# Test-time-training layer: the masked copies of keys and queries move from GpSimd to ScalarE

## The chip, the cores and the metric

The kernel runs on one core of one Trainium2 chip. The metric is device time in microseconds for one execution of the whole program, the median of several runs. The profile is of one further execution on the same program. TensorE, VectorE, ScalarE and GpSimd are the four engines that compute; SyncE (SP) only starts transfers here.

## The reference, cut to what matters

The program is a chain of eight layers, `x = x + layer(layernorm(x))`. The change lies in the fifth, the attention part of layer 2, a test-time-training layer. It has 32 heads of 8 values and goes through the tokens in steps of 16. Each head carries a small weight `W1` (8x8) and a bias `b1` from step to step and corrects both by a gradient:

```python
def step(carry, x):
    W1_s, b1_s = carry
    xq, xk, xv, eta_mb = x
    Z1 = xk @ W1_s + b1_s
    grad = _ln_fused_l2_bwd(Z1, xv - xk, ln_w, ln_b)
    Attn1 = jnp.tril(xq @ xk.swapaxes(-1, -2))
    b1_bar = b1_s - jnp.tril(eta_mb) @ grad
    Z1_bar = xq @ W1_s - eta_mb * Attn1 @ grad + b1_bar
    last_eta = eta_mb[:, :, -1, :, None]
    W1_new = W1_s - (last_eta * xk).swapaxes(-1, -2) @ grad
    b1_new = b1_s - jnp.sum(last_eta * grad, axis=-2, keepdims=True)
    out = xq + _ln(Z1_bar, ln_w, ln_b)
```

In this program 2 x 1024 tokens are laid out as two sequences, so there are 64 such steps, each of which depends on the one before it.

## The kernel before, in words

The layer is the function `ttt2`. First it projects the normed input to keys and queries, `kT` and `qT`, with the 256 features on the partitions (two chunks of 128, `DC`) and the tokens along the row; `kT` and `qT` hold all 2048 tokens. VectorE copies them out of PSUM (line 2322). The token-side form of the keys, of the targets and of the learning rates is staged, written to DRAM and read back by SP's transfers as `packed`, in four spans of 16 steps.

Then comes the loop over 64 steps (`STEPS2`). Each engine runs its own instruction list, and semaphores alone order the engines. In step m:

- TensorE adds the last bias gradient (`bias_last`, line 2086), then computes `loss(m)` (line 2097): 16 matmuls whose stationary operand is `k_wide`, and whose moving operand is `wq`, which holds the weights and the masked queries `q_wide` side by side. It needs the masks (`k_ready`, `q_ready`) and the weights (`w_ready`). Behind the loss it does the bias update of the step before (line 2118), the outputs of the step before (lines 2134 and 2145, the latter ending in `out_done`), the bias base of the next step (line 2077), and last `update(m)` (line 2110), which needs VectorE's gradient `g` and GpSimd's `k_tok`, and adds into the weights in PSUM.
- ScalarE squares the loss (line 2224), takes the root of its sum (line 2227) and copies the bias (line 2231); the first copy of the bias (line 2219) stands ahead of the loop.
- VectorE copies the weights from PSUM with masks (lines 2345 and 2350), and then makes `g` from the loss in 18 operations, from `sumsq` (line 2357) over the reciprocal `rroot` (2366), `Zg` (2369) and the second `Gu` (2398) to `g` (2404). `Zg` is the product of `Zc` and `gain`, `Gu` that of `u_rate` and `sumGu`; all four lie in SBUF.
- GpSimd makes the masked operands. A head takes 8 of the 128 partitions, and the matmul needs, for each head, a copy of the keys in which only that head's partitions are left. `spread` (line 2003) multiplies the 16 tokens by a 0/1 mask with broadcast: for the keys by `row_head`, 8 copies, for the queries by `row_group`, 2 copies. It does this once for each of the two sequences, so there are four such products in a step: two of 128x256 for `k_wide`, two of 128x64 for `q_wide`. Then it makes `k_tok` (line 2024, two products of 128x256) from the token-side keys.

GpSimd's part of step m waits for the loss of step m - 2 (`z_done`) ahead of `k_wide`, which has two buffers, for the outputs of step m - 3 (`out_done`) ahead of `q_wide`, which has three, and for the update of step m - 2 (`upd_done`) ahead of `k_tok`, which has two. So it works two steps ahead of TensorE.

Of the kernel before, what the change touches and what calls it, by code (L numbers as in the profile page):

```python
# [18 lines left out]
ALU = mybir.AluOpType  # L19
ACT = mybir.ActivationFunctionType  # L20
# [3 lines left out]
B, S, D = 2, 1024, 256  # L24
# [3 lines left out]
DC = D // P  # L28
# [94 lines left out]
def spread_over(ap, axis, n):  # L123

    wide = ap.unsqueeze(axis)
    shape = list(wide.shape)
    shape[axis] = n
    return wide.to_broadcast(shape)
# [1628 lines left out]
TH, TD, MB = 32, 8, 16  # L1757
STEPS2 = S // MB
TG = TH // MB
# [19 lines left out]
def ttt2(core):  # L1779
# [13 lines left out]
    with ExitStack() as ctx:  # L1793
        def sb(name, shape, dt=F32):
            return core.sb(ctx, name, shape, dt)
# [27 lines left out]
        con = {k: sb("t2_" + k, list(v.shape)) for k, v in ttt_constants().items()}  # L1823
# [14 lines left out]
        kT = sb("t2_kT", [P, DC, TOK])  # L1838
        qT = sb("t2_qT", [P, DC, TOK])
# [4 lines left out]
        k_wide = sb("t2_k_wide", [P, 2, NB, 8, MB])  # L1844
        k_tok = sb("t2_k_tok", [P, 2, NB, P])
        wq = sb("t2_wq", [P, 3, NB, WQ])
        w_now, q_wide = wq[:, :, :, 0:TG * TD], wq[:, :, :, TG * TD:WQ]
# [17 lines left out]
        g = sb("t2_g", [P, 2, NGRP, TD])  # L1865
# [22 lines left out]
        proj_ready = core.sem("t2_proj_ready")  # L1888
# [8 lines left out]
        k_ready = core.sem("t2_k_ready")  # L1897
        q_ready = core.sem("t2_q_ready")
        z_done = core.sem("t2_z_done")
        upd_done = core.sem("t2_upd_done")  # L1900
        out_done = core.sem("t2_out_done")
# [61 lines left out]
        PROJ = DC * NCH  # L1963
        stages = [(kT, w_k), (qT, w_q)]

        def tokens(m):
            return [slice(b * S + m * MB, b * S + (m + 1) * MB) for b in range(B)]

        with nc.Block() as block:
# [20 lines left out]
            @block.gpsimd  # L1990
            def _(pool):
                pool.memset(eps8[:, :], TD * TT_EPS).then_inc(consts, 1)
                pool.memset(eps1[:, :], TT_EPS).then_inc(consts, 1)
                pool.memset(ones[:, :], 1.0 / D).then_inc(consts, 1)
                pool.iota(steps_of[:, :], [[1, MB]], base=1, channel_multiplier=0,
                          allow_small_or_imprecise_dtypes=True).then_inc(consts, 1)
                pool.wait_ge(w_in, 16 * len(loads))
                pool.wait_ge(proj_ready, 2 * PROJ)
                pool.wait_ge(prep, 16)

                def spread(out, src, mask, heads):

                    return pool.tensor_tensor(out, spread_over(src, 2, heads),  # L2003
                                              spread_over(spread_over(mask, 1, src.shape[1]), 3, MB), ALU.mult)

                for m in range(STEPS2):
                    p = m % 2
                    if m >= 2:
                        pool.wait_ge(z_done, m - 1)
                    for b, at in enumerate(tokens(m)):  # L2010
                        spread(k_wide[:, p, b * DC:(b + 1) * DC], kT[:, :, at], con["row_head"][:, :], 8).then_inc(k_ready, 1)
                    if m >= 3:
                        pool.wait_ge(out_done, m - 2)
                    for b, at in enumerate(tokens(m)):
                        spread(q_wide[:, m % 3, b * DC:(b + 1) * DC, :].rearrange("p a (g t) -> p a g t", g=TG), qT[:, :, at],
                               con["row_group"][:, 0::TD], TG).then_inc(q_ready, 1)

                    if m % SPAN == 0:
                        pool.wait_ge(pack_in[m // SPAN], 16 * B * 8)
                    if m >= 2:  # L2020
                        pool.wait_ge(upd_done, m)
                    for b in range(B):
                        own = packed[:, b, m, K_AT].rearrange("p (k e) -> p k e", e=TD)
                        pool.tensor_tensor(k_tok[:, p, b * DC:(b + 1) * DC, :].rearrange("p c (g h e) -> p (c g) h e", g=TG, h=8),  # L2024
                                           spread_over(own, 2, 8),
                                           spread_over(spread_over(head_w[:, :], 1, DC * TG), 3, TD),
                                           ALU.mult).then_inc(ktok_ready, 1)

            @block.tensor
            def _(pe):  # L2030
# [58 lines left out]

                def loss(m):  # L2090

                    pe.wait_ge(k_ready, B * (m + 1))
                    pe.wait_ge(q_ready, B * (m + 1))
                    pe.wait_ge(w_ready, m + 1)
                    for a in range(NB):
                        for k in range(2):
                            mm = pe.matmul(ps[k * HALF:(k + 1) * HALF, Z_BANKS[m % 2], a * WQ:(a + 1) * WQ],
                                           k_wide[:, m % 2, a, k * 4:(k + 1) * 4].rearrange("p h t -> p (h t)"),
                                           wq[:, m % 3, a, :], start=False, stop=a == NB - 1, skip_group_check=True)
                    mm.then_inc(z_done, 1)  # L2100
# [72 lines left out]
                for i in range(PROJ):  # L2173
                    c, ch = i % DC, i // DC
# [15 lines left out]
                for t in range(NT):  # L2190
# [3 lines left out]
                    at = slice(t * P, (t + 1) * P)  # L2194
# [8 lines left out]
            @block.scalar  # L2203
            def _(act):
                norm_scalar(act, n)
                act.wait_ge(w_in, 16 * len(loads))
                for i, t in enumerate(tile_order):
                    act.wait_ge(tok_done, i + 1)
                    if i >= STAGES:
                        act.wait_ge(pack_out[i % STAGES], 16 * (i // STAGES))  # L2210
                    act.activation(stage[:, i % STAGES, :, K_AT], ps[:, i % 2, 0:D].rearrange("p (h k) -> p h k", h=8),
                                   ACT.Copy).then_inc(k_staged, 1)
                    act.wait_ge(lr_raw_ready, i + 1)
                    act.activation(stage[:, i % STAGES, :, LR_AT], lr_raw[:, i % 2, :].rearrange("p (h k) -> p h k", h=8),
                                   ACT.Sigmoid).then_inc(lr_staged, 1)
                act.wait_ge(consts, 4)
                act.wait_ge(prep, 10)
                act.wait_ge(b_upd_done, 1)
                act.activation(b_now[:, 0, :], ps[0:8, B_BANK, 0:NGRP * TD], ACT.Copy).then_inc(b_ready, 1)
                for m in range(STEPS2):  # L2220
                    act.wait_ge(z_done, m + 1)
                    if m >= 1:
                        act.wait_ge(sumsq_ready, m)
                    act.activation(sq[:, :, :].rearrange("p (a g) e -> p a (g e)", g=TG), z_of[m % 2],
                                   ACT.Square).then_inc(sq_ready, 1)
                    act.wait_ge(sumsq_ready, m + 1)
                    act.activation(root[:, :], sumsq[:, :], ACT.Sqrt, bias=eps8[:, 0:1]).then_inc(root_ready, 1)
                    if 1 <= m < STEPS2 - 1:
                        act.wait_ge(b_upd_done, m + 1)
                        act.wait_ge(base_done, m)  # L2230
                        act.activation(b_now[:, m % 2, :], ps[0:8, B_BANK, 0:NGRP * TD], ACT.Copy).then_inc(b_ready, 1)
                act.wait_ge(zT_ready, STEPS2)
                for i in range(PROJ):
                    c, ch = i % DC, i // DC
                    act.activation(z2[:, c, ch * CH:(ch + 1) * CH], zT[:, c, ch * CH:(ch + 1) * CH],
                                   ACT.Square).then_inc(z2_ready, 1)
                for i in range(PROJ):
                    c, ch = i % DC, i // DC
                    act.wait_ge(var_done, i + 1)
                    act.activation(rstdT[:, c, ch * CH:(ch + 1) * CH], ps[:, i % 4, :], ACT.Sqrt,  # L2240
                                   bias=eps1[:, 0:1]).then_inc(std_ready, 1)
                for i in range(PROJ):
                    c, ch = i % DC, i // DC
                    act.wait_ge(centred, i + 1)
                    act.activation(z2[:, c, ch * CH:(ch + 1) * CH], zT[:, c, ch * CH:(ch + 1) * CH],
                                   ACT.Square).then_inc(y2_ready, 1)
                for t in range(NT):
                    act.wait_ge(o_done, t + 1)
                    act.activation(post_std[:, t:t + 1], ps[:, t % 4, D:D + 1], ACT.Sqrt,
                                   bias=eps1[:, 0:1]).then_inc(pstd_ready, 1)  # L2250
# [1076 lines left out]
```

## Time and profile before

| | us |
|---|---|
| median of three runs | 2518.86 (2513.8 to 2519.13) |
| the profiled execution | 2516.97 |
| its span, from the first to the last instruction | 2515.2 |
| TensorE matmuls busy | 1902.5 (76%) |
| VectorE busy | 1336.4 (53%) |
| GpSimd busy | 727.4 (29%) |
| ScalarE busy | 649.3 (26%) |
| GpSimd's `k_wide` products, 128 of 620 ns | 76.6 |
| GpSimd's `k_tok` products, 128 of 625 ns | 77.3 |
| GpSimd's `q_wide` products, 128 of 322 ns | 38.6 |

Times in the profile are microseconds from the start of the span. A row of the timeline has the start, the duration, the engine, the line of the program, the operation, what it writes and reads, and a count where several equal instructions were merged; a bracket at its end gives the idle time of the engine ahead of it and whose work ended it. The granted clock of TensorE is a share of 2.4 GHz. The busy shares are averages over eight layers with different limits; the loop of this layer runs from 1410 to 1804 us.

### The profile page before, as it was taken

The numbers are of one execution on the slowest core, as the hardware profiler recorded it, in microseconds if no ns is written. First come the engines' busy times: TensorE is split into PE (matmuls) and PEld (weight loads), VectorE is DVE, ScalarE is ACT, GpSimd is POOL, SyncE is SP. The second block draws the span as 40 slices with busy tenths as digits, with TensorE's granted clock in tenths as the row PEclk, the third lists the DMA queues.
The fourth block names the chain that finished last, engine by engine and source line by source line (L and its number), as shares of the span: only waits on it lengthen the run. The fifth ranks groups of instructions, "written<-read, shape, count | busy, mean of one in ns | idle before, by whom it ended". The sixth has DMA issues, their size and how long they took to land. (4 is left out here: it accounts for less than half of the span.)

```text
span 2515.2 us, 38183 instructions
## 1 busy us (share of the span) xinstructions
PE 1902.5 (76%) x14235; PEld 1333.9 (53%) x14235; DVE 1336.4 (53%) x3492; ACT 649.3 (26%) x1192; POOL 727.4 (29%) x1009
## 2 busy tenths in 40 slices
PE   4699999888992466646977888888757979965653
PEld 2344444566771156543666577777534636644442
DVE  4477666421224699994323577777774042254222
ACT  2155565222221433321102011110212112214220
POOL 4211111040005066631310344544200000017884
PEclk9799999888996799987988755555578975567997
DMA  3701110163212022210005200000000000064856
GB/s 104 149 3 52 23 30 2 60 230 128 66 58 70 27 80 71 76 51 0 1 21 108 44 2 2 2 2 2 1 6 30 1 11 0 1 190 118 192 95 153
DMA packets 113169, 142.17 MB, mean 57 GB/s; under 512 B 36663, under 2 KB 93532, under 8 KB 112988
## 3 DMA queue, kind: packets, MB, share of 16 engines
q1 hardware_dynamic: 95452, 110.36, 15.7%
q0 software_dynamic: 15360, 27.28, 5.3%
q8 instruction: 116, 1.90, 0.3%
q10 hardware_dynamic: 2176, 2.10, 0.3%
q14 instruction: 65, 0.53, 0.1%
HBM read 96.66 MB, written 43.02 MB: 56 GB/s over the span
## 5 line engine op out<-in xcount | busy, mean ns | idle before, releaser
L708 DVE TENSOR_REDUCE a_negmax<-ps 128x1 f32<-128x512 f32 (+3 forms) x384 | 207.4, 555 | 82.8 <-PE ps L539 37.6
L1359 POOL TENSOR_TENSOR s_drive<-s_size,s_b_wide 128x1024 f32<-128x1024 f32 x64 | 150.6, 2354 | 139.1 <-DVE s_h L1514 71.8
L674 ACT ACTIVATE a_prob<-ps 128x1024 f32<-128x1024 f32 (+1 forms) x192 | 155.4, 811 | 109.7 <-PE ps L569 71.3
L1414 PE MATMUL ps<-ident,s_part 128*128 128x128 f32 x1024 | 129.2, 280 | 65.8 <-DVE s_part L1522 65.8
L1414 PEld LDWEIGHTS ps<-ident,s_part 128*128 128x128 f32 x1024 | 123.1, 194 | 76.1 <-DVE s_part L1522 71.6
L97 PE MATMUL ps<-ident,xn 128*128 128x128 f32 x256 | 53.2, 377 | 128.8 <-DVE xn L84 127.3
L1514 DVE TENSOR_TENSOR_SCAN s_h<-ps,s_drive 128x1024 f32<-128x1024 f32 x64 | 146.5, 2290 | 2.6 <-POOL s_drive L1359 2.6
L536 PE MATMUL ps<-a_k_stack,a_q_stack 96*128 96x512 bf16 (+3 forms) x384 | 130.9, 344 | 4.6 <-DVE a_negmax L708 2.8
L1558 PE MATMUL ps<-xnT,f_w1T 128*128 128x512 f32 x256 | 115.6, 612 | 11.6 <-DVE f_w2T L2545 7.6
L1569 PE MATMUL ps<-f_w2T,f_hT 128*128 128x256 f32 x512 | 116.6, 386 | 5.2 <-DVE f_hT L1751 5.2
L2110 PE MATMUL ps<-t_g,t_k_tok 128*64 128x8 f32 x1024 | 65.8, 255 | 69.2 <-DVE t_g L2404 69.2
L97 PEld LDWEIGHTS ps<-ident,xn 128*128 128x128 f32 x256 | 41.2, 196 | 141.3 <-DVE xn L84 134.9
L1463 ACT ACTIVATE ps<-s_dt,s_a_neg 128x1024 f32<-128x1024 f32 x64 | 71.5, 1118 | 166.6 <-DVE s_h L1514 157.6
L2024 POOL TENSOR_TENSOR t_k_tok<-t_packed,t_head_w 128x256 f32<-128x256 f32 x128 | 77.3, 625 | 113.5 <-PE ps L2110 113.5
L2003 POOL TENSOR_TENSOR t_k_wide<-t_kT,t_row_head 128x256 f32<-128x256 f32 x128 | 76.6, 620 | 113.4 <-DVE t_qT L2322 95.3
L1569 PEld LDWEIGHTS ps<-f_w2T,f_hT 128*128 128x128 f32 x512 | 97.7, 193 | 20.9 <-DVE f_hT L1751 5.2
L2981 POOL DMA_INDIRECT acc_rows<-m_ye,m_row_i x64 | 100.7, 1573 | 23.8 <-issue 17.8
L565 PE MATMUL ps<-a_q_stack,a_k_stack 99*128 99x512 bf16 (+3 forms) x384 | 104.2, 333 | 0.8 <-ACT a_q_stack L661 0.7
L1192 DVE TENSOR_TENSOR m_h<-m_silu,ps 128x341 f32<-128x341 f32 x55 | 28.1, 511 | 142.2 <-ACT m_silu L1074 142.2
L2110 PEld LDWEIGHTS ps<-t_g,t_k_tok 128*64 128x64 f32 x1024 | 61.6, 221 | 79.2 <-issue 79.2
L582 PE MATMUL ps<-a_prob,a_v 128*17 128x256 f32 (+3 forms) x1536 | 100.0, 333 | 2.8 <-DVE a_o L717 2.3
L3173 DVE TENSOR_TENSOR m_hT<-m_silu,ps 96x128 f32<-96x128 f32 x64 | 18.1, 283 | 153.1 <-ACT m_silu L3100 153.1
(466 smaller groups left out, 4272.7 us busy)
## 6 DMA issues: line engine op xcount, KB each, us to landing
s_b_wide<-s_b_rows SPq DMA_DIRECT2D x32, 512.0 KB, 3.7
m_w_gu<-L_ffn_gate_up SPq DMA_DIRECT2D x64, 192.0 KB, 3.4
a_parts<-a_part SPq DMA_DIRECT2D x48, 128.0 KB, 2.0
a_q_stack<-a_parts SPq DMA_DIRECT2D x96, 64.0 KB, 2.9
a_k_stack<-a_parts SPq DMA_DIRECT2D x96, 64.0 KB, 3.0
m_w_d<-L_ffn_down SPq DMA_DIRECT2D x64, 96.0 KB, 3.8
m_w<-L_ffn_w13T SPq DMA_DIRECT2D x2, 2728.0 KB
m_xe_rows<-m_zeros SPq DMA_DIRECT2D x13, 384.0 KB, 6.0
```

Source lines behind the costliest of these rows:

```text
L536: mm = pe.matmul(ps[:, bank, 0:w], q_stack[0:SROWS, g % 2, j, b * S + qt * P:b * S + (qt + 1) * P], k_stack[0:SROWS, g % 2, j, b * S + h * ...
L565: mm = pe.matmul(ps[:, bank, q0:CH], k_stack[0:MROWS.stop, g % 2, j, b * S + kb * P:b * S + (kb + 1) * P], q_stack[0:MROWS.stop, g % 2, j, ...
L582: mm = pe.matmul(ps[32 * j:32 * j + VROW, O_BANK, at], v[:, b * TPB + kb, g * QUAD + j, :], prob[:, every % 2, j, at], start=kb + e == 0, ...
L674: act.activation(prob[:, s % 2, i % 2 * 2:i % 2 * 2 + 2, q0:CH], ps[:, bank:bank + 2, q0:CH], ACT.Exp).then_inc(exp_ready, 1)
L708: dve.tensor_reduce(negmax[:, g % 2, r, h, i:i + 1], ps[:, PIECE_BANK + every % 2, 0:w], AX.X, ALU.max, negate=True).then_inc(max_ready, 1)
L1359: pool.tensor_tensor(drive[:, s % 2, :], dtx[:, c, span(i)], b_wide[:, i % WIDE, :], ALU.mult).then_inc(drive_ready, 1)
L1414: mm = pe.matmul(y_at(t, s % DC), part[:, s % 2, t * P:(t + 1) * P], ident[:, :], start=False, stop=s % PER_B >= PER_B - DC, skip_group_ch ...
L1514: dve.tensor_tensor_scan(h[:, s % 2, :], wide(DECAY_BANK), drive[:, s % 2, :], 0.0, ALU.mult, ALU.add).then_inc(h_ready, 1)
L1558: mm = pe.matmul(f.ps[:, s % UP_BANKS, :], f.w1T[:, c, m * P:(m + 1) * P], f.xnT[:, c, ch * CH:(ch + 1) * CH], start=c == 0, stop=c == DC - 1)
L1569: mm = pe.matmul(f.ps[:, DOWN_BANK + d % 2, 0:D], f.hT[:, ch % 2, m, t * P:(t + 1) * P], f.w2T[:, m, :], start=m == 0, stop=m == FC - 1)
L2110: mm = pe.matmul(ps[k * HALF:(k + 1) * HALF, W_BANK, a * TD:(a + 1) * TD], k_tok[:, p, a, k * HALF:(k + 1) * HALF], g[:, p, a * TG + k, :] ...
L2981: pool.indirect_dma_start(out=acc_rows[a][:, :], out_offset=bass.IndirectOffsetOnAxis(row_i[:, j:j + 1], 0), in_=ye[:, j % YR, :], in_offs ...
```

## The change

GpSimd's four masked products of each step go, and with them its waits for the projections, for the loss and for the outputs. It keeps `k_tok`. ScalarE makes the same values by ten activations (`Copy`) in each step, with one column of the mask as the per-partition scale: eight for the keys, two for the queries, each over both sequences at once (128x64). The masks of steps 0 and 1 are made ahead of the first copy of the bias; those of step m + 2 at the end of ScalarE's part of step m. TensorE's two waits count ten activations instead of four products. Nothing else is changed.

```diff
@@ gpsimd
                 pool.wait_ge(w_in, 16 * len(loads))
-                pool.wait_ge(proj_ready, 2 * PROJ)
                 pool.wait_ge(prep, 16)
-
-                def spread(out, src, mask, heads):
-
-                    return pool.tensor_tensor(out, spread_over(src, 2, heads),
-                                              spread_over(spread_over(mask, 1, src.shape[1]), 3, MB), ALU.mult)
 
                 for m in range(STEPS2):
                     p = m % 2
-                    if m >= 2:
-                        pool.wait_ge(z_done, m - 1)
-                    for b, at in enumerate(tokens(m)):
-                        spread(k_wide[:, p, b * DC:(b + 1) * DC], kT[:, :, at], con["row_head"][:, :], 8).then_inc(k_ready, 1)
-                    if m >= 3:
-                        pool.wait_ge(out_done, m - 2)
-                    for b, at in enumerate(tokens(m)):
-                        spread(q_wide[:, m % 3, b * DC:(b + 1) * DC, :].rearrange("p a (g t) -> p a g t", g=TG), qT[:, :, at],
-                               con["row_group"][:, 0::TD], TG).then_inc(q_ready, 1)
-
                     if m % SPAN == 0:
                         pool.wait_ge(pack_in[m // SPAN], 16 * B * 8)
@@ tensor, loss(m)
-                    pe.wait_ge(k_ready, B * (m + 1))
-                    pe.wait_ge(q_ready, B * (m + 1))
+                    pe.wait_ge(k_ready, 8 * (m + 1))
+                    pe.wait_ge(q_ready, TG * (m + 1))
                     pe.wait_ge(w_ready, m + 1)
@@ scalar
                 act.wait_ge(consts, 4)
                 act.wait_ge(prep, 10)
+                act.wait_ge(proj_ready, 2 * PROJ)
+
+                def masked(m):
+
+                    at = slice(m * MB, (m + 1) * MB)
+                    k_in = kT[:, :, :].rearrange("p c (b s) -> p b c s", b=B)[:, :, :, at]
+                    q_in = qT[:, :, :].rearrange("p c (b s) -> p b c s", b=B)[:, :, :, at]
+                    for h in range(8):
+                        act.activation(k_wide[:, m % 2, :, h, :].rearrange("p (b c) t -> p b c t", b=B), k_in, ACT.Copy,
+                                       scale=con["row_head"][:, h:h + 1]).then_inc(k_ready, 1)
+                    if m >= 3:
+                        act.wait_ge(out_done, m - 2)
+                    for k in range(TG):
+                        act.activation(q_wide[:, m % 3, :, k * MB:(k + 1) * MB].rearrange("p (b c) t -> p b c t", b=B), q_in,
+                                       ACT.Copy, scale=con["row_group"][:, k * TD:k * TD + 1]).then_inc(q_ready, 1)
+
+                masked(0)
+                masked(1)
                 act.wait_ge(b_upd_done, 1)
                 act.activation(b_now[:, 0, :], ps[0:8, B_BANK, 0:NGRP * TD], ACT.Copy).then_inc(b_ready, 1)
                 for m in range(STEPS2):
...
                         act.activation(b_now[:, m % 2, :], ps[0:8, B_BANK, 0:NGRP * TD], ACT.Copy).then_inc(b_ready, 1)
+                    if m + 2 < STEPS2:
+                        masked(m + 2)
                 act.wait_ge(zT_ready, STEPS2)
```

## Rows read from the trace of the kernel before

**Rows 1.** Busy time by engine, 100 us of the loop: length, engines, clock, transfers.

```profile
1510.00:1610.00 100.00, 81.98 (x1220) 71.34 (x1220) 75.78 (x408) 10.07 (x48) 49.35 (x98) 0.50 0.01 2
```

**Rows 2.** Waits in the loop: who waited for whom, total us, times, longest.

```profile
ACT t_sq L2224 <- PE ps L2097: 328.5, 64, 6.9
```

**Rows 3.** Timeline of a usual step of the loop: start, duration, engine, line.

```profile
1601.51 1.03 PE L2110 MATMUL ps<-t_g,t_k_tok 128*64 128x8 f32 x16 [0.98 <-DVE t_g L2404]
...
1607.58 1.03 PE L2110 MATMUL ps<-t_g,t_k_tok 128*64 128x8 f32 x16 [0.98 <-DVE t_g L2404]
...
1609.02 1.10 PE L2097 MATMUL ps<-t_wq,t_k_wide 128*64 128x48 f32 x16
...
1610.15 0.23 ACT L2224 ACTIVATE t_sq<-ps 128x64 f32<-128x64 f32 x1 [5.15 <-PE ps L2097]
1610.20 1.20 POOL L2003 TENSOR_TENSOR t_k_wide<-t_kT,t_row_head 128x256 f32<-128x256 f32 x2 [0.30 <-PE ps L2097]
...
1610.87 0.20 ACT L2231 ACTIVATE t_b_now<-ps 8x64 f32<-8x64 f32 x1
...
1611.12 0.36 DVE L2369 TENSOR_TENSOR t_Zg<-t_Zc,t_gain 128x64 f32<-128x64 f32 x1
...
1611.23 1.02 PE L2145 MATMUL ps<-t_wq,t_w_wide 128*64 128x16 f32 x16
...
1612.35 0.61 POOL L2003 TENSOR_TENSOR t_wq<-t_qT,t_row_group 128x64 f32<-128x64 f32 x2 [0.95 <-PE ps L2145]
...
1612.72 0.32 DVE L2398 TENSOR_TENSOR t_Gu<-t_u_rate,t_sumGu 128x64 f32<-128x64 f32 x1
```

**Rows 4.** Timeline of step 62, in which GpSimd has no masks left to make.

```profile
1789.85 1.03 PE L2110 MATMUL ps<-t_g,t_k_tok 128*64 128x8 f32 x16 [0.98 <-DVE t_g L2404]
...
1790.96 1.21 POOL L2024 TENSOR_TENSOR t_k_tok<-t_packed,t_head_w 128x256 f32<-128x256 f32 x2 [1.80 <-PE ps L2110]
...
1792.31 0.38 PE L2118 MATMUL ps<-t_g,t_head_w 128*8 128x64 f32 x2
...
1793.27 0.20 DVE L2366 RECIPROCAL t_rroot<-t_root 128x8 f32<-128x8 f32 x1
1793.39 0.22 DVE L2369 TENSOR_TENSOR t_Zg<-t_Zc,t_gain 128x64 f32<-128x64 f32 x1
...
1794.85 0.22 DVE L2398 TENSOR_TENSOR t_Gu<-t_u_rate,t_sumGu 128x64 f32<-128x64 f32 x1
...
1795.68 1.03 PE L2110 MATMUL ps<-t_g,t_k_tok 128*64 128x8 f32 x16 [0.75 <-DVE t_g L2404]
```

**Rows 5.** ScalarE's timeline in the scan layer; groups by line and shape, last row.

```profile
816.73 0.23 ACT L1430 ACTIVATE s_a_neg<-s_a_log 128x32 f32<-128x32 f32 x1
816.86 0.39 ACT L1432 ACTIVATE s_d_diag<-ident,s_d_col 128x128 f32<-128x128 f32 x1
...
816.86 0.68 ACT L1432 ACTIVATE s_d_diag<-ident,s_d_col 128x128 f32<-128x128 f32 x2
...
L2211 ACT ACTIVATE t_stage<-ps 128x256 f32<-128x256 f32 x16 | 6.2, 385 | 42.0 <-PE ps L2043 28.6 <-DMA t_packs<-t_stage 13.4
```

**Rows 6.** Timeline of the start of the loop, steps 0 and 1.

```profile
1410.26 1.19 POOL L2003 TENSOR_TENSOR t_k_wide<-t_kT,t_row_head 128x256 f32<-128x256 f32 x2 [95.33 <-DVE t_qT L2322]
...
1410.90 0.21 ACT L2219 ACTIVATE t_b_now<-ps 8x64 f32<-8x64 f32 x1 [29.39 <-PE ps L2063]
...
1412.07 0.67 PE L2097 MATMUL ps<-t_wq,t_k_wide 128*64 128x48 f32 x16 [0.47 <-issue]
...
1414.65 0.20 DVE L2366 RECIPROCAL t_rroot<-t_root 128x8 f32<-128x8 f32 x1 [0.95 <-ACT t_root L2227]
...
1418.91 1.03 PE L2110 MATMUL ps<-t_g,t_k_tok 128*64 128x8 f32 x16 [5.91 <-DVE t_g L2404]
```

**Rows 7.** VectorE's timeline: 512 elements in the loop, 4096 behind it.

```profile
1607.47 0.69 DVE L2406 TENSOR_TENSOR t_g_wide<-t_g,t_tok_head 128x512 f32<-128x512 f32 x1
...
1808.11 4.42 DVE L2422 TENSOR_TENSOR x<-x,t_v_row 128x4096 f32<-128x4096 f32 x1
```

## Prediction

> **What bounds the kernel now.** The change lies in one layer, the test-time-training layer, and there in its loop of 64 steps, from 1410 to 1804 us of the span. I read the busy time of the engines in that stretch first, then who waits for whom, then two steps instruction by instruction, then the first microseconds of the loop.
>
> In the loop no engine is full [rows 1]: in 100 us TensorE has 82 us of matmuls at a granted clock of 0.50, VectorE 76, GpSimd 49, ScalarE 10. The waits say what it is instead: a chain through the engines [rows 2]. ScalarE waits 328.5 us in 64 steps for TensorE's losses; TensorE waits in each step for VectorE's gradient `g` [rows 3]. One step is: update (L2110), weights to SBUF (L2345), loss (L2097), square (L2224), 18 operations of VectorE, `g`, update. From update to update it takes 1607.58 - 1601.51 = 6.07 us [rows 3]. GpSimd is not in this chain: it always has its masked copies ready two steps ahead.
>
> It is beside the chain all the same. In [rows 3] GpSimd's two `k_wide` products run from 1610.20 to 1611.40, and VectorE's `Zg` (L2369, both inputs in SBUF) starts inside them at 1611.12 and takes 0.36 us. GpSimd's two `q_wide` products (L2003, out tile `wq`) run from 1612.35 to 1612.96, and VectorE's `Gu` (L2398) starts inside them at 1612.72 and takes 0.32. The loop contains its own control: the masks of steps 62 and 63 are made by step 61, so the step that begins at 1789.85 has everything but these products [rows 4]. There `Zg` takes 0.22 and `Gu` 0.22, and from update to update it is 1795.68 - 1789.85 = 5.83 us. The sum agrees: 0.14 + 0.10 = 0.24 of the 0.24 us. So the masked products on GpSimd cost the chain about 0.235 us a step (6.065 against 5.83), though no wait names them. What GpSimd keeps, the token-side keys `k_tok`, runs in that short step too, at 1790.96, beside operations of VectorE that read PSUM with one input.
>
> **The change, part by part.**
>
> *GpSimd loses the masks.* Four products in each of 64 steps go. From the first update (1418.91 [rows 6]) to the one at 1789.85 there are 61 steps; two steps are short already. 61 x 0.235 = 14.3 us gained. `k_tok` does not move: in [rows 4] it starts 0.08 us after the update's matmuls end, with 1.80 us of idle GpSimd time before it, so it waited for the update and not for the masks ahead of it. Its first two, for steps 0 and 1, now run during the projections, as soon as the packed tokens of the first span are in; VectorE only copies PSUM there. SP's queue isn't touched. What is late next: TensorE waits 0.98 us for `g` in the usual step and 0.75 in the short one [rows 3, 4], so VectorE's chain stays the bound.
>
> *ScalarE gains ten copies a step.* Eight copies of keys and two of queries, each 128x64 from SBUF to SBUF with a column as scale. Their price is not in this loop. The nearest row is in the scan layer, two copies of 128x128 with a column as scale [rows 5]: 0.39 us for one, 0.68 for two back to back, so one per 0.29 us. The cost of an element is (385 - 225)/192 = 0.83 ns, from a 128x256 copy of 385 ns [rows 5] and the 128x64 square (0.23 us, [rows 3]); 64 elements fewer take off 0.05. I take 0.24 us each, the row that has the same scale operand. From below: 0.13 us, the time from one start to the next behind the 128x32 activation ahead of it [rows 5]. From above: 0.39, no overlap at all.
>
> In a step they stand behind the copy of the bias, which starts at 1610.87, 0.72 after the square at 1610.15, and lasts 0.20 [rows 3]. So they run from 0.92 to 0.92 + 10 x 0.24 = 3.32 us after the square, and the next square isn't due until 5.83. The cover is ScalarE's own wait (5.15 us before the square [rows 3]); it is gone when a copy costs (5.83 - 0.92)/10 = 0.49 us, over the upper bound. The two query copies also wait for `out_done` of the step before, whose matmuls (L2145) run from 1611.23 to about 1612.25, 2.1 us after the square; the eight key copies end at 0.92 + 1.92 = 2.84. No wait. What is queued behind them is the next square alone, with 2.5 us to spare, and TensorE uses the masks two steps later. Cost in the loop: nothing.
>
> *The start isn't covered.* GpSimd began the masks of step 0 at 1410.26 and TensorE's first loss ran at 1412.07 [rows 6]. Now ScalarE makes the masks of steps 0 and 1, 20 copies, ahead of the first copy of the bias, for which the loss waits: 1410.26 + 20 x 0.24 = 1415.06 instead of 1410.90, 4.16 us later. I keep the 1.17 us from that copy to the loss; it can shrink by a few tenths, since GpSimd's queries ended it. After the loss step 0 gets shorter: from the reciprocal (1414.65) to the update (1418.91) it took 4.26 us with GpSimd's products of steps 1 and 2 beside it, and 2.41 in the short step (1793.27 to 1795.68): 1.85 gained [rows 4, 6].
>
> TensorE's clock belongs here too. The first loss took 0.67 us for its 16 matmuls, in the steps they take 1.10 [rows 3, 6], the two levels of 2.4 and 1.2 GHz. TensorE will stand nearly idle for some four us ahead of that loss. If it ran at 1.2 GHz it would take 0.43 us more, and I count that in. The Trainium skill ("TensorE: Matmul & The Clock Gate", Part 1: The HAM clock gate) has the half rate as the default that only activity lifts, and would have the 0.43 lost; by the old loss's own row it would not be, and the sum would be 0.43 better.
>
> Start: 4.16 + 0.43 - 1.85 = 2.7 us lost. With 0.13 a copy it is 2.2 less, 0.5 lost; with 0.39 it is 3.0 more, 5.7 lost.
>
> *Sum.* 14.3 - 2.7 = 11.6 us gained, 8.6 to 13.8 by the bounds. The profiled execution took 2516.97 us (span 2515.2): 2505.4. The median of the three runs is 2518.86, 1.9 above it, and would give 2507.3. I put 2506 between them.
>
> **Rivals.**
>
> *Nothing is gained, since GpSimd isn't what stretches VectorE.* Then `Zg` and `Gu` stay at 0.36 and 0.32, and also step 0 stays long: 2516.97 + 4.6 = 2521.5. For it: in the usual step no wait names GpSimd. Against it: the short step is a full one otherwise; it has the bias update (L2118) too, which the last step lacks [rows 4]. Seven in a hundred.
>
> *ScalarE's SBUF traffic does to VectorE what GpSimd's did.* The copies lie from 0.92 to 3.3 us after the square, over most of VectorE's operations up to `g`. If these lost two thirds of the 0.24 us again, 61 x 0.16 = 9.8 of the 14.3 would be gone and 1.8 left: 2515. Against it: a VectorE sum of 128x4096, both inputs in SBUF, took 4.42 us while ScalarE squared and rooted into SBUF beside it [rows 7]; 512 elements took 0.69 [rows 7] and 64 took 0.22 (`Zg` of [rows 4]), 1.05 ns an element, so 4096 would take 4.45 alone. Eight in a hundred.
>
> *Slower: ScalarE becomes the bound.* The mechanism is its order: the square of step m + 1 stands behind ten copies, and everything in the chain behind the square. It decides from 0.50 us a copy on: there the step is 5.92 and the start 7.9 us later, which is level. At 0.55 a step is 0.92 + 5.5 = 6.42, 61 x 0.355 = 21.7, the start 8.9: 2548. For it: ten instructions do what four did, on short strided runs of 16 elements. Against it: the dearest row with such an operand is 0.39 for twice the elements. Six in a hundred.
>
> *TensorE's clock rises in the loop.* Busy for 5.0 of 5.83 us (82% of 6.07 is 5.0), it might be granted 2.4 GHz; the loss would take 0.43 less and the update, of as many matmuls and 1.03 long, about 0.4: 62 x 0.83 = 51 more, 2454. Against it: 0.50 throughout at 82 us of 100 [rows 1], and a faster TensorE would be less busy. Five in a hundred.
>
> **How the numbers follow.** The forecast, a gain of 7 to 17 us, has 74 in a hundred: 2506, its own range 2501 to 2512. To hold 8 in 10 I stretch it a little to both sides, for the scatter of the three runs (2513.8 to 2519.13) and part of the second rival: 2500 to 2513. A change of 0.2%, 5 us, is about what can be told from none here. Faster by more: the forecast, the clock and half of the second rival, 0.83. Within it: the rest of the second rival and the first, 0.11. Slower: 0.06.
>
> **What would show it.** Right: from update to update 5.83 us in all steps, `Zg` and `Gu` at 0.22, ScalarE at some 3.2 us of work a step with a wait of 2 us or more left ahead of the square, 20 copies ending near 1415, the first update near 1421.6 if the loop begins at the same place of the span. Wrong in the price: copies not near 0.24 apart. Wrong in the mechanism: steps of 6.07 with GpSimd idle, or VectorE's operations longer where the copies lie. The prediction falls if the square starts right behind a copy instead of behind the loss, or if the loop keeps its length.

## The result, and the profile after

The changed kernel takes 2504.39 us, the median of five runs (2501.12 to 2505.97), against 2518.86 for the kernel before. The ratio is 0.9948, with a 95% interval from 0.9934 to 0.9962; measured again later it was 0.9956 (0.9942 to 0.9970). Its profiled execution took 2501.12 us, its span is 2499.4.

The busy time of the engines in 100 us of the loop answers to [rows 1]; columns as there.

```profile
1510.00:1610.00 100.00, 85.22 (x1273) 74.11 (x1273) 75.26 (x428) 51.13 (x221) 20.54 (x34) 0.50 0.01 2
```

ScalarE went from 10 to 51 us, GpSimd from 49 to 21, and TensorE did more matmuls in the same time, at the same clock of 0.50. The waits of the loop answer to [rows 2]:

```profile
POOL t_k_tok L2008 <- PE ps L2094: 342.9, 62, 59.9
ACT t_sq L2226 <- PE ps L2081: 164.7, 64, 4.9
```

ScalarE still waits for the loss in every step, half as long in total as before. GpSimd now waits for nothing but the update. One step of the changed kernel, on the timeline, answers to [rows 3]:

```profile
1597.52 1.03 PE L2094 MATMUL ps<-t_g,t_k_tok 128*64 128x8 f32 x16 [0.74 <-DVE t_g L2408]
...
1598.63 1.21 POOL L2008 TENSOR_TENSOR t_k_tok<-t_packed,t_head_w 128x256 f32<-128x256 f32 x2 [4.55 <-PE ps L2094]
...
1600.09 0.22 ACT L2226 ACTIVATE t_sq<-ps 128x64 f32<-128x64 f32 x1 [2.53 <-PE ps L2081]
...
1600.91 2.00 ACT L2210 ACTIVATE t_k_wide<-t_kT,t_row_head 128x64 f32<-128x64 f32 x8
...
1601.06 0.22 DVE L2373 TENSOR_TENSOR t_Zg<-t_Zc,t_gain 128x64 f32<-128x64 f32 x1
...
1602.52 0.22 DVE L2402 TENSOR_TENSOR t_Gu<-t_u_rate,t_sumGu 128x64 f32<-128x64 f32 x1
...
1602.82 0.57 ACT L2215 ACTIVATE t_wq<-t_qT,t_row_group 128x64 f32<-128x64 f32 x2
...
1603.35 1.03 PE L2094 MATMUL ps<-t_g,t_k_tok 128*64 128x8 f32 x16 [0.74 <-DVE t_g L2408]
```

From update to update it is 1603.35 - 1597.52 = 5.83 us, where it was 6.07. So it is, within 0.05 us, in 60 of the 63 steps; the other three take 6.12 to 6.18 us, and the same three took 6.26 to 6.42 in the kernel before. What makes them longer stays open. `Zg` and `Gu` take 0.22 us, though ScalarE's copies lie beside both. `k_tok` starts at the same place behind the update. The ten copies end at 1603.39, and 2.5 us of waiting are left ahead of the next square. The start of the loop answers to [rows 6]:

```profile
1405.17 2.01 ACT L2210 ACTIVATE t_k_wide<-t_kT,t_row_head 128x64 f32<-128x64 f32 x8 [28.72 <-DVE t_qT L2326]
...
1409.95 0.20 ACT L2221 ACTIVATE t_b_now<-ps 8x64 f32<-8x64 f32 x1
...
1410.29 0.48 PE L2061 MATMUL ps<-t_b_now,t_head_tok 8*64 8x64 f32 x4 [4.56 <-ACT t_b_now L2221]
...
1410.70 1.09 PE L2081 MATMUL ps<-t_wq,t_k_wide 128*64 128x48 f32 x16
...
1413.71 0.20 DVE L2370 RECIPROCAL t_rroot<-t_root 128x8 f32<-128x8 f32 x1 [0.94 <-ACT t_root L2229]
...
1416.10 1.03 PE L2094 MATMUL ps<-t_g,t_k_tok 128*64 128x8 f32 x16 [3.90 <-DVE t_g L2408]
```

Counted from the first mask, the first update came 8.65 us later before (1410.26 to 1418.91) and comes 10.93 us later now: 2.28 lost. From the first update to the last it was 382.61 us (1418.91 to 1801.52) and is 368.30 (to 1784.40): 14.31 gained.

The layer's loop as a whole is best compared between two marks that all kernels have: VectorE's first `t_bT`, right behind the projections, and ScalarE's first square behind the loop. Both on the timeline, of the kernel before, then of the changed one:

```profile
1410.04 0.15 DVE L2325 SCALAR_TENSOR_TENSOR t_bT<-t_mean_bT,t_b_row 128x4 f32<-128x4 f32 x1
...
1804.65 4.27 ACT L2235 ACTIVATE xnT<-xn 128x512 f32<-128x512 f32 x8 [5.58 <-DVE xn L2336]
```

```profile
1404.97 0.15 DVE L2329 SCALAR_TENSOR_TENSOR t_bT<-t_mean_bT,t_b_row 128x4 f32<-128x4 f32 x1
...
1787.54 4.27 ACT L2239 ACTIVATE xnT<-xn 128x512 f32<-128x512 f32 x8 [5.58 <-DVE xn L2340]
```

That is 394.61 us before and 382.57 after, 12.04 less. The spans differ by 15.8: the rest is 5.1 us ahead of the first mark, and 1.3 the other way behind the second. That code is the same in both kernels, and in the profiles of the ten runs below the first mark lies anywhere from 1404.4 to 1409.7. Two profiles of the changed kernel have it at 1404.97 and 1406.39. So this rest is most likely scatter between executions, and the length between the marks says more of a change in this layer than the span does.

### The profile page after: what moved, and what is told of

Its sections match the earlier page's. It is cut to its first block and busy times, and to the rows that moved or that the text cites. A ratio compares the mean times of both kernels' runs of the same rounds, so it can differ in the third digit from the quotient of the medians.

```text
span 2499.4 us, 38567 instructions
## 1 busy us (share of the span) xinstructions
PE 1902.7 (76%) x14235; PEld 1332.7 (53%) x14235; DVE 1320.4 (53%) x3492; ACT 801.1 (32%) x1832; POOL 612.5 (25%) x753
## 3 DMA queue, kind: packets, MB, share of 16 engines
q1 hardware_dynamic: 95452, 110.36, 15.8%
## 5 line engine op out<-in xcount | busy, mean ns | idle before, releaser
L2210 ACT ACTIVATE t_k_wide<-t_kT,t_row_head 128x64 f32<-128x64 f32 x512 | 127.9, 331 | 28.7 <-DVE t_qT L2326 28.7
L1558 PE MATMUL ps<-xnT,f_w1T 128*128 128x512 f32 x256 | 116.2, 615 | 11.6 <-DVE f_w2T L2549 7.6
L1009 PE MATMUL ps<-m_w,m_xeT 128*128 x312 | 96.4, 451 | 0.0
```

The lines of the kernel that those rows point to most:

```text
L1558: mm = pe.matmul(f.ps[:, s % UP_BANKS, :], f.w1T[:, c, m * P:(m + 1) * P], f.xnT[:, c, ch * CH:(ch + 1) * CH], start=c == 0, stop=c == DC - 1)
L2210: act.activation(k_wide[:, m % 2, :, h, :].rearrange("p (b c) t -> p b c t", b=B), k_in, ACT.Copy, scale=con["row_head"][:, h:h + 1]).then ...
```

## The experiments

The theory (A): a product of GpSimd, which reads SBUF, holds up an operation of VectorE with two inputs in SBUF that starts inside it, and that, not any wait, made the step 6.07 us. The rivals: it takes both products or only the first to do it; the order in which the masks get ready does it; any traffic of GpSimd does it; ScalarE's copies cost something that the gain hides. All lengths between the two marks are in the table, each from one profile, and beside them the length of one usual step.

| kernel | ratio to before (95%) | first mark to second, us | a step, us |
|---|---|---|---|
| before | | 394.61 | 6.07 |
| changed | 0.9948 (0.9934 to 0.9962) | 382.57 | 5.83 |
| changed, again | 0.9956 (0.9942 to 0.9970) | 382.25 | 5.82 |
| queries only on ScalarE | 0.9975 (0.9965 to 0.9985) | 387.70 | 5.97 |
| keys only on ScalarE | 0.9996 (0.9986 to 1.0006) | 392.40 | 6.02 |
| old products beside | 1.0006 (0.9996 to 1.0015) | 396.88 | 6.07 |
| fills beside | 0.9956 (0.9939 to 0.9972) | 382.17 | 5.83 |
| 18 copies a step | 0.9951 (0.9936 to 0.9967) | 382.23 | 5.82 |
| 26 copies a step | 1.0240 (1.0222 to 1.0259) | 453.65 | 6.98 |
| first two steps on GpSimd | 0.9944 (0.9930 to 0.9957) | 378.40 | 5.83 |
| the same, again | 0.9932 (0.9908 to 0.9955) | 377.72 | 5.82 |
| keys moved on GpSimd | 0.9939 (0.9919 to 0.9959) | 377.75 | 5.82 |

**Queries only on ScalarE.** Half of the change undone: GpSimd makes the keys' masks as before.

```diff
 # scalar, masked(m)
-                    for h in range(8):
-                        act.activation(k_wide[:, m % 2, :, h, :].rearrange("p (b c) t -> p b c t", b=B), k_in, ACT.Copy,
-                                       scale=con["row_head"][:, h:h + 1]).then_inc(k_ready, 1)
 # gpsimd, ahead of k_tok
+                    if m >= 2:
+                        pool.wait_ge(z_done, m - 1)
+                    for b, at in enumerate(tokens(m)):
+                        spread(k_wide[:, p, b * DC:(b + 1) * DC], kT[:, :, at], con["row_head"][:, :], 8).then_inc(k_ready, 1)
```

> The queries' two copies stay on ScalarE; the keys' two products go back to GpSimd. Theory A (each product of GpSimd stretches the operation of VectorE that starts inside it): the keys' products stretch Zg alone, so Zg 0.36 and Gu 0.22 us, a step of 5.83 + 0.14 = 5.97 us; 61 steps give 61 x 0.095 = 5.8 us of the 14.3, the start gains or loses under 2 us since only four copies stand ahead of the first loss: about 6 us under the kernel before, ratio 0.997 to 0.998. Rival B (nothing is stretched by one product alone, it takes both): a step of 5.83, ratio 0.993. Rival C (the keys' products do it all, Gu is late only because Zg was): a step of 6.07, ratio 0.999 to 1.001.

Measured: 0.9975, steps of 5.97 us. The timeline of a step:

```profile
1601.81 1.20 POOL L2003 TENSOR_TENSOR t_k_wide<-t_kT,t_row_head 128x256 f32<-128x256 f32 x2 [0.30 <-PE ps L2091]
...
1602.72 0.36 DVE L2380 TENSOR_TENSOR t_Zg<-t_Zc,t_gain 128x64 f32<-128x64 f32 x1
...
1604.32 0.22 DVE L2409 TENSOR_TENSOR t_Gu<-t_u_rate,t_sumGu 128x64 f32<-128x64 f32 x1
```

`Zg` is held up and `Gu` is not, as theory A had it; rivals B and C are out. The products end at 1603.01 and `Zg` at 1603.08.

**Keys only on ScalarE.** The other half undone: GpSimd makes the queries' masks as before.

```diff
 # scalar, masked(m)
-                    if m >= 3:
-                        act.wait_ge(out_done, m - 2)
-                    for k in range(TG):
-                        act.activation(q_wide[:, m % 3, :, k * MB:(k + 1) * MB].rearrange("p (b c) t -> p b c t", b=B), q_in,
-                                       ACT.Copy, scale=con["row_group"][:, k * TD:k * TD + 1]).then_inc(q_ready, 1)
 # gpsimd, ahead of k_tok
+                    if m >= 3:
+                        pool.wait_ge(out_done, m - 2)
+                    for b, at in enumerate(tokens(m)):
+                        spread(q_wide[:, m % 3, b * DC:(b + 1) * DC, :].rearrange("p a (g t) -> p a g t", g=TG), qT[:, :, at],
+                               con["row_group"][:, 0::TD], TG).then_inc(q_ready, 1)
```

> The keys' eight copies stay on ScalarE; the queries' two products go back to GpSimd, started by the outputs. Theory A: Zg 0.22 and Gu 0.32 us, or another operation of VectorE with two inputs in SBUF that now falls inside the products; a step of 5.83 + 0.10 = 5.93 us; 61 x 0.135 = 8.2 us gained, less about 2 us at the start for 16 copies ahead of the first loss: ratio 0.997 to 0.998. Rival B: a step of 5.83. Rival C: a step of 5.83 as well, but with Gu at 0.22 though GpSimd's products lie beside it.

Measured: 0.9996 and 6.02 us a step, not 5.93. The timeline shows a second operation inside the products:

```profile
1606.51 0.55 POOL L2003 TENSOR_TENSOR t_wq<-t_qT,t_row_group 128x64 f32<-128x64 f32 x2 [2.45 <-PE ps L2140]
1606.60 0.29 DVE L2404 SCALAR_TENSOR_TENSOR t_G<-t_sumG,t_G 128x64 f32<-128x64 f32 x1
1606.81 0.33 DVE L2408 TENSOR_TENSOR t_Gu<-t_u_rate,t_sumGu 128x64 f32<-128x64 f32 x1
```

The subtraction ahead of `Gu` (L2404 here, L2394 in the kernel before) takes 0.29 us here and 0.21 in the kernel before:

```profile
1612.59 0.21 DVE L2394 SCALAR_TENSOR_TENSOR t_G<-t_sumG,t_G 128x64 f32<-128x64 f32 x1
```

There `Zg` had come 0.14 us late, and by then the first query product was nearly over when the subtraction started, 0.24 us behind the product's start; here it starts 0.09 behind it and is caught, and `Gu` by the second product. So the two costs don't add up: the queries' products alone take 0.19 us a step and the keys' alone 0.14, both together 0.24. The expectation named such an operation as possible, but counted only the 0.10 us that `Gu` had lost, as if the others kept their places; with a ratio of 0.997 to 0.998 expected, it missed.

**Old products beside.** The whole change stays, and GpSimd makes its four products besides, into spare tiles.

```diff
+        k_spare = sb("t2_k_spare", [P, 2, NB, 8, MB])
+        q_spare = sb("t2_q_spare", [P, 3, NB, TG * MB])
 # gpsimd, ahead of k_tok, with the old waits
+                    for b, at in enumerate(tokens(m)):
+                        spread(k_spare[:, p, b * DC:(b + 1) * DC], kT[:, :, at], con["row_head"][:, :], 8).then_inc(spare_done, 1)
...
+                    for b, at in enumerate(tokens(m)):
+                        spread(q_spare[:, m % 3, b * DC:(b + 1) * DC, :].rearrange("p a (g t) -> p a g t", g=TG), qT[:, :, at],
+                               con["row_group"][:, 0::TD], TG).then_inc(spare_done, 1)
```

> The changed kernel, and GpSimd makes its old four products besides, at their old places in its order, into a spare tile that nobody reads. Theory A: Zg 0.36 and Gu 0.32 again, a step of 6.07 us, and with the start still late (4.2 us) and step 0 long again the time is some 4 us over the kernel before, ratio 1.000 to 1.003. Rival D (the gain comes from the masks being ready in another order, not from GpSimd's silence): a step of 5.83, ratio 0.994 to 0.996.

Measured: 1.0006, steps of 6.07 us. The gain is gone with the masks still made by ScalarE:

```profile
1600.74 1.20 POOL L2006 TENSOR_TENSOR t_k_spare<-t_kT,t_row_head 128x256 f32<-128x256 f32 x2 [0.23 <-PE ps L2100]
...
1601.66 0.36 DVE L2392 TENSOR_TENSOR t_Zg<-t_Zc,t_gain 128x64 f32<-128x64 f32 x1
...
1602.89 0.61 POOL L2006 TENSOR_TENSOR t_q_spare<-t_qT,t_row_group 128x64 f32<-128x64 f32 x2 [0.95 <-PE ps L2148]
...
1603.27 0.32 DVE L2421 TENSOR_TENSOR t_Gu<-t_u_rate,t_sumGu 128x64 f32<-128x64 f32 x1
```

So it is GpSimd's products beside VectorE, and not the order of the masks (rival D). The length between the marks is 2.3 us over the kernel before, not 4: the first `g` comes 10.8 us behind the first mark as in the changed kernel, so step 0 was not long again. With the loss later, GpSimd's first products are over when VectorE's work of step 0 begins.

**Fills beside.** In place of those products GpSimd fills the spare tiles with zeros, for about as long.

```diff
+                    pool.memset(k_spare[:, p, :], 0.0).then_inc(spare_done, 1)
...
+                    pool.memset(q_spare[:, p, :], 0.0).then_inc(spare_done, 1)
```

> The changed kernel, and GpSimd fills two spare tiles with zeros at the places of the old products, for about as long (128x1280, some 1.2 us by the 0.951 us of a 128x1024 fill in the trace before, and 128x512, some 0.55). It writes SBUF and reads none. Theory A in its narrow form (it is GpSimd's reads that hold up VectorE's second input; so also the Trainium skill, SBUF - State Buffer, Who interferes with whom): a step of 5.83 us, Zg and Gu 0.22, ratio 0.994 to 0.996. In its wide form (any SBUF work of GpSimd does it): Zg 0.36, Gu about 0.32, a step near 6.07, ratio 1.000 to 1.003.

Measured: 0.9956 and 5.83 us a step. The timeline has the fills where the products were, and VectorE's operations at their short times:

```profile
1601.26 1.17 POOL L2009 MEMSET t_k_spare<- 128x1280 f32 x1 [0.28 <-PE ps L2092]
...
1602.20 0.22 DVE L2384 TENSOR_TENSOR t_Zg<-t_Zc,t_gain 128x64 f32<-128x64 f32 x1
...
1603.41 0.53 POOL L2012 MEMSET t_q_spare<- 128x512 f32 x1 [0.98 <-PE ps L2140]
...
1603.66 0.22 DVE L2413 TENSOR_TENSOR t_Gu<-t_u_rate,t_sumGu 128x64 f32<-128x64 f32 x1
```

`Zg` and `Gu` start inside the fills and are not held up. GpSimd's writes don't matter here; what the products have besides is their reads. The Trainium skill says so ("SBUF — State Buffer", Who interferes with whom): a VectorE instruction with two inputs in SBUF contends with a GpSimd instruction that reads SBUF, not with one that only writes it. This pair of runs agrees, `Zg` with 0.36 us against 0.22. It does not separate the products' reads from their arithmetic, which the fills lack too.

**18 and 26 copies a step.** ScalarE makes 8, or 16, more copies of the same kind behind its ten, which nobody reads.

```diff
                         masked(m + 2)
+                        at = slice((m + 2) * MB, (m + 3) * MB)
+                        for h in range(8):
+                            act.activation(spare[:, m % 2, h, :].rearrange("p (b c t) -> p b c t", b=B, c=DC),
+                                           kT[:, :, :].rearrange("p c (b s) -> p b c s", b=B)[:, :, :, at], ACT.Copy,
+                                           scale=con["row_head"][:, h % 8:h % 8 + 1])
```

> The changed kernel, and ScalarE makes eight more copies of the same kind in each step behind its ten, into a spare tile that nobody reads. Theory (ten copies are hidden by ScalarE's wait for the loss; they start 0.82 us after the square and come 0.239 us apart, so 18 end at 5.2 us, ahead of the next square at 5.83): steps of 5.83, the wait ahead of the square down from 2.5 to 0.6 us, the time of the changed kernel within 1 us. Rival (ScalarE's traffic or its order costs the chain something already): steps longer than 5.85 us, ratio 0.996 or more.

> The same with sixteen more copies, 26 in all. Theory: ScalarE is the bound, a step is 0.82 + 26 x 0.239 = 7.0 us, no wait ahead of the square, 62 x 1.2 = 74 us more than the changed kernel, about 2578 us, ratio 1.02 to 1.03. Rival (the square can pass the copies, or they overlap more): steps under 6.5 us.

Measured: 0.9951 with 18 copies, 382.23 us between the marks, as the changed kernel; 1.0240 with 26, a median of 2576.64 us and 453.65 between the marks, 71.4 more, 1.15 a step. The square of a step with 18 copies, then two roots of the kernel with 26, one step apart, and the square between them:

```profile
1602.91 0.22 ACT L2227 ACTIVATE t_sq<-ps 128x64 f32<-128x64 f32 x1 [0.62 <-PE ps L2082]
```

```profile
1599.76 0.30 ACT L2230 ACTIVATE t_root<-t_sumsq,t_eps 128x8 f32<-128x8 f32 x1 [0.28 <-DVE t_sumsq L2367]
...
1602.44 3.91 ACT L2239 ACTIVATE t_spare<-t_kT,t_row_head 128x64 f32<-128x64 f32 x16
...
1606.26 0.20 ACT L2227 ACTIVATE t_sq<-ps 128x64 f32<-128x64 f32 x1
1606.74 0.30 ACT L2230 ACTIVATE t_root<-t_sumsq,t_eps 128x8 f32<-128x8 f32 x1 [0.29 <-DVE t_sumsq L2367]
```

With 18 the square waits 0.62 us for the loss, where it waited 2.53; with 26 it waits for nothing and starts behind the last copy, and a step is 6.98 us; 0.82 and 26 copies of 0.239 make 7.0. So ten copies are hidden altogether, and eighteen still are; the slower rival of the prediction would have become true between 18 and 26.

**First two steps on GpSimd.** GpSimd makes the masks of steps 0 and 1 by its old products, with a semaphore of their own; ScalarE begins with step 2.

```diff
 # gpsimd, behind k_tok of steps 0 and 1
+                    if m == 2:
+                        pool.wait_ge(proj_ready, 2 * PROJ)
+                        for f in range(2):
+                            for b, at in enumerate(tokens(f)):
+                                spread(k_wide[:, f, b * DC:(b + 1) * DC], kT[:, :, at], con["row_head"][:, :], 8).then_inc(first_ready, 1)
+                            for b, at in enumerate(tokens(f)):
+                                spread(q_wide[:, f, b * DC:(b + 1) * DC, :].rearrange("p a (g t) -> p a g t", g=TG), qT[:, :, at],
+                                       con["row_group"][:, 0::TD], TG).then_inc(first_ready, 1)
 # scalar
-                masked(0)
-                masked(1)
```

> GpSimd makes the masks of steps 0 and 1 by its old products, after its token-side keys of these steps; ScalarE makes those of all later steps. Theory (the start costs the changed kernel 2.3 us, of which 4.8 us of copies and 0.4 us of a slow first loss are lost and 1.85 us of a shorter step 0 are won): from the last projection's copy to the first update 8.65 - 1.85 = 6.8 us instead of the changed kernel's 10.9, the first loss 0.67 us long; steps of 5.83; some 4 us under the changed kernel, ratio to the kernel before 0.9930 to 0.9935. Rival (the loop takes up what the start gives, or GpSimd's products stretch step 0 anyway): no more than 1 us under the changed kernel.

> The changed kernel once more, beside the run with the first two steps on GpSimd. By both theories 2504 us, ratio 0.993 to 0.996.

> The kernel with the first two steps' masks on GpSimd once more, in one call with the run before. Its layer was 3.9 us shorter than the changed kernel's in the profiles, its median only 1.9. If the layer decides and the rest is scatter: a median some 4 us under 2504.2 on this pass, 2500 to 2502, ratio 0.993 to 0.9945. If the shorter start is given back elsewhere in every run: 2502 to 2504, ratio 0.9945 to 0.9955.

Measured: 2502.16 us against 2504.05 for the changed kernel measured beside it, less than the 4 us expected, and 2498.10 the second time (0.9932), below the 2500 to 2502 expected. The timeline of the second time:

```profile
1407.72 1.20 POOL L2003 TENSOR_TENSOR t_k_wide<-t_kT,t_row_head 128x256 f32<-128x256 f32 x2 [47.83 <-DVE t_qT L2341]
...
1408.42 0.21 ACT L2236 ACTIVATE t_b_now<-ps 8x64 f32<-8x64 f32 x1 [29.38 <-PE ps L2061]
...
1409.48 0.67 PE L2098 MATMUL ps<-t_wq,t_k_wide 128*64 128x48 f32 x16 [0.37 <-POOL t_wq L2003]
...
1414.47 1.03 PE L2111 MATMUL ps<-t_g,t_k_tok 128*64 128x8 f32 x16 [3.90 <-DVE t_g L2423]
```

The first update comes 1414.47 - 1407.72 = 6.75 us behind the first mask (6.8 expected, 10.93 in the changed kernel), and the first loss takes 0.67 us again, as in the kernel before. Between the marks it is 3.9 and 4.5 us shorter than the changed kernel's second profile. The medians, 1.9 apart, don't settle it by themselves: the intervals of the ratios overlap. The second median lies lower, at about the ratio that the layer's length would give, but its six runs spread over 10.8 us (2493.11 to 2503.87), and the changed kernel was not measured beside it.

**Keys moved on GpSimd.** Queries on ScalarE; GpSimd makes the keys' masks, but behind `k_tok`, so that the update starts them and not the loss.

```diff
 # gpsimd
-                    if m >= 2:
-                        pool.wait_ge(z_done, m - 1)
-                    for b, at in enumerate(tokens(m)):
-                        spread(k_wide[:, p, b * DC:(b + 1) * DC], kT[:, :, at], con["row_head"][:, :], 8).then_inc(k_ready, 1)
...
                                            ALU.mult).then_inc(ktok_ready, 1)
+                    if m == 0:
+                        pool.wait_ge(proj_ready, 2 * PROJ)
+                    if m >= 2:
+                        pool.wait_ge(z_done, m - 1)
+                    for b, at in enumerate(tokens(m)):
+                        spread(k_wide[:, p, b * DC:(b + 1) * DC], kT[:, :, at], con["row_head"][:, :], 8).then_inc(k_ready, 1)
```

> GpSimd keeps the keys' products, but makes them right behind its token-side keys, started by the update, instead of behind the loss; the two query copies stay on ScalarE. After the update's end GpSimd then works for about 0.08 + 1.21 + 1.20 = 2.5 us, and Zg starts 2.5 us after it: the products lie beside operations of VectorE with at most one input in SBUF. Theory A (what counts is when GpSimd reads SBUF, not who makes the masks): Zg and Gu 0.22, steps of 5.83 to 5.88 us, and with four copies ahead of the first loss some 378 to 381 us from the last projection's bias (L2325 in the kernel before) to the first square behind the loop, against 382.3 in the changed kernel; ratio to the kernel before 0.993 to 0.995. Rival (GpSimd's keys cost the chain wherever they lie): steps of 5.97 us as in the run with the queries alone on ScalarE, ratio 0.9975.

Measured: 2500.50 us, 0.9939, steps of 5.82, and 377.75 us between the marks (378 to 381 expected). The timeline:

```profile
1603.57 1.20 POOL L2002 TENSOR_TENSOR t_k_wide<-t_kT,t_row_head 128x256 f32<-128x256 f32 x2
...
1604.82 0.22 DVE L2381 TENSOR_TENSOR t_Zg<-t_Zc,t_gain 128x64 f32<-128x64 f32 x1
```

The products end at 1604.77, just ahead of `Zg`. The same products that cost 0.14 us a step in the first experiment cost nothing here. So it is the place of GpSimd's reads in the step that counts, and the keys' products, two thirds of the masks' time, need not leave GpSimd. No run moves the queries' products in the same way. By the length between the marks this kernel and the one before it are the shortest, both some 4.5 us under the changed one.

## Why the prediction was right, and where it was off

*The gain in the loop.* Right, 14.31 us against 14.3. It came from step 62 of the kernel before [rows 4], where GpSimd happened to have no masks to make; `Zg` and `Gu` went to the times they have there, and 60 of 63 steps to its 5.83. The experiments show the cause: the products bring the 6.07 back, the fills don't. One reading was off without consequence: beside the first two `k_tok` (from 1354.92 us) VectorE did not only copy PSUM, it took one input from PSUM and one from SBUF.

*The price of a copy.* Right: 0.33 us each and 4.78 us for 20 of them (1405.17 to 1409.95), 0.239 apart, against 0.24 taken from the scan layer [rows 5].

```profile
L2210 ACT ACTIVATE t_k_wide<-t_kT,t_row_head 128x64 f32<-128x64 f32 x512 | 127.9, 331 | 28.7 <-DVE t_qT L2326 28.7
```

*The cover in the loop.* Right: the copies begin 0.82 us after the square, not 0.92, since the first of them starts 0.10 us before the copy of the bias has ended; the wait left is 2.5 us. The point where the cover ends was put at 0.49 us a copy, which is 20 copies of 0.24; the runs put it between 18 and 26.

*The start.* Mis-sized: 2.28 us lost, not 2.7. The term is the 1.17 us from the first bias copy to the first loss; it is 0.75 now (1409.95 to 1410.70), as the queries no longer end it. The prediction named this as possible and kept the larger value. The rest of the start held: 20 copies cost 4.78 us; the first loss took 1.09 instead of 0.67 us, after TensorE had waited 4.56; and from the reciprocal to the update step 0 took 2.39 us (2.41 expected). The granted clock was 1.00 around the first loss of the kernel before (1412 to 1413 us) and is 0.50 around this one (1410.2 to 1412). On the clock the trace sides with the rule of the Trainium skill that the prediction weighed ("TensorE: Matmul & The Clock Gate", Part 1: The HAM clock gate).

*The sum and the span.* 12.0 us between the marks against 11.6. The medians differ by 14.5, with an interval of the ratio that reaches from 9.6 to 16.6 us; the profiled executions differ by 15.85. What goes beyond 12 lies in layers that the change doesn't touch. In the later measurement the medians differ by 2515.85 - 2504.05 = 11.8, so what went beyond 12 at first is most likely scatter.

*The rivals.* That nothing is gained: out. That ScalarE's traffic does to VectorE what GpSimd's did: out, since `Zg` and `Gu` take 0.22 beside ten copies, and also beside 26 (a mean of 222 and 218 ns). That ScalarE becomes the bound: out at ten copies and at 18, true at 26. That TensorE's clock rises: out, 0.50 at 85 us of matmuls in 100.

## What to carry to other kernels

An engine that nobody waits for can still be in the chain: compare the durations of one operation over all steps, and look for a step in which a neighbour happens to be silent. Before work is moved to another engine, see whether it can be moved to another place in the step; for the keys that gave the same gain here, with a shorter start, since ScalarE then made only the queries' masks there. Where work moved to an idle engine is hidden in the loop, look at the first steps, where nothing hides it.

## What the runs showed of the hardware

An operation of VectorE that was held up ended 0.07 to 0.08 us after GpSimd's product: `Zg` at 1611.48 behind 1611.40 and `Gu` at 1613.04 behind 1612.96 [rows 3], `Zg` at 1603.08 behind 1603.01 with the queries only on ScalarE, `Gu` at 1607.14 behind 1607.06 with the keys only. So it did not run slower, it waited for the product's end; 64 elements at the prediction's 1.05 ns an element are 0.07 us, an estimate of what was left to do then. That fits the Trainium skill ("SBUF — State Buffer", Summary: rules for kernel authors), by which the one that comes second is blocked until the first is done. GpSimd may be the one that waits, too: its pair of query products took 0.61 us in the kernel before, where the subtraction was not held up, and 0.55 with the keys only, where it was; no run tests this. I had not expected how much hangs on a tenth of a microsecond: the subtraction ahead of `Gu` was caught when it started 0.09 us into the products and not when it started 0.24 into them.
